# Graph attention over 8192 nodes: unit 0 in 16 transfers, a as one row, moved orders and exp table, chunk 2 normalised by ScalarE

### Which function is being tuned?

```python
# x: (8192, 128) f32, adj: (8192, 8192) int32 of 0 and 1, W: (128, 128), a: (256, 1)
h = jnp.maximum(_layernorm(x, axis=-1), 0.0)
Wh = h @ W
s1 = Wh @ a[:128, 0]
s2 = Wh @ a[128:, 0]
e = leaky_relu(s1[:, None] + s2[None, :], negative_slope=0.2)
attention = softmax(where(adj > 0, e, -9e15), axis=1)
out = x + elu(attention @ Wh)
```

### What was edited?

Unit 0 of adj comes in 16 transfers of a quarter group each, with a semaphore of its own; ScalarE orders group 2 first and group 3 after its first square root. The vector a is brought in as one row and turned by two small matmuls. ScalarE's orders of units 2, 3 and 4 move, and its exp table is loaded by a small activation after the second relu. GpSimd no longer normalises chunk 2; ScalarE does, after the gate of unit 1. On VectorE the z of the first products, the copy of the second products, the statistics of chunk 3 and the seeds of chunks 3 and 4 change places; on PE turns 4 to 7, the products of chunk 2 and the number of warming matmuls.

```diff
@@ -80,7 +80,7 @@
+        a_row = weights[0:1, 0, 0:2 * F]
...
@@ -208,6 +211,15 @@
+        def load_first_unit(eng, group, parts):
+            for b in parts:
+                rows = adj_runs[0][:, b, 0, :, group * RUN:(group + 1) * RUN]
+                eng.dma_start(raw[group * SQ:(group + 1) * SQ, 0, b * 4:(b + 1) * 4, :], rows).then_inc(unit0_in, 16)
+        def landed(band, u):
+            slot = u % RAW_SLOTS
+            return band * (UNITS // RAW_SLOTS * 64) + (u // RAW_SLOTS + (1 if slot else 0)) * 64
...
@@ -235,12 +247,14 @@
                 load_x(sp, 0, group)
-            for k in range(2):
-                sp.dma_start(a21[:, 1 - k:2 - k], a[k * F:(k + 1) * F, :]).then_inc(a_in, 16)
+            sp.dma_start(a_row, a.rearrange("f o -> o f")).then_inc(a_in, 16)
             for k in range(1, EARLY + 1):
                     load_x(sp, k, group)
-            for u in range(RAW_SLOTS):
+            load_first_unit(sp, 0, range(QUAD))
+            load_first_unit(sp, 1, range(QUAD))
+            load_rows(ROWS_BEHIND[0], (0, 1))
+            for u in range(1, RAW_SLOTS):
                 load_unit(sp, 0, u, (0, 1))
...
@@ -349,11 +364,6 @@
             late_variances(EARLY)
-            link(nc.gpsimd.tensor_scalar(mean[:, EARLY * STEPS:(EARLY + 1) * STEPS], late_total[:, :], 0.5, None, ALU.mult))
-            pool.wait_ge(xt_ready, 2)
-            normalise(EARLY, 0)
-            normalise(EARLY, 1)
             for n in range(EARLY + 1, CHUNKS):
...
@@ -411,7 +421,7 @@
                     load_x(act, k, group)
-            load_unit(act, 0, 0, (2, 3))
+            load_first_unit(act, 2, range(QUAD))
...
@@ -449,6 +459,7 @@
             deviations(0)
+            load_first_unit(act, 3, range(QUAD))
             act.wait_ge(norms_done, 1)
...
@@ -458,12 +469,11 @@
             relu(1)
-            load_unit(act, 0, 2, (2, 3))
+            nc.scalar.activation(spare[:, :], identf[:, 0:1], ACT.Exp)
                 def form_gates(band, u):
-                    turn = u // RAW_SLOTS + 1
-                    act.wait_ge(raw_in[u % RAW_SLOTS], band * (UNITS // RAW_SLOTS * 64) + turn * 64)
+                    act.wait_ge(raw_in[u % RAW_SLOTS], landed(band, u))
                     if not isinstance(band, int) or band * UNITS + u >= GATE_SLOTS:
...
@@ -501,7 +511,7 @@
                 def first_words():
-                    act.wait_ge(raw_in[0], 64)
+                    act.wait_ge(unit0_in, UNIT0_PIECES * 16)
                     nc.scalar.activation(gate[:, 0, :, 0:P], raw[:, 0, :, 0:P], ACT.Sign).then_inc(first_gates, 1)
...
@@ -524,19 +534,29 @@
                     first_words()
-                    load_rows(2)
                     exp_rows(0)
                     relu(3)
-                    load_ahead(1)
+                    load_unit(act, 0, 2, (2, 3))
+                    load_rows(2)
+                    load_unit(act, 0, 3, (2,))
                     for u in range(1, UNITS):
+                        if u == 2:
+                            load_unit(act, 0, 4, (2,))
                         form_gates(0, u)
-                        if 2 <= u < UNITS - 1:
+                        if u == 1:
+                            load_unit(act, 0, 3, (3,))
+                        if u == 2:
+                            load_unit(act, 0, 4, (3,))
+                            load_rows(4)
+                        if 3 <= u < UNITS - 1:
                             load_ahead(u)
                             source_factors(3)
+                            normalise(2, 0)
+                            normalise(2, 1)
                             relu(4)
...
@@ -680,11 +701,13 @@
             nc.vector.tensor_copy(wt[:, :], ps[:, 4, 0:P]).then_inc(wt_ready, 1)
+            dve.wait_ge(a_turned, 1)
+            nc.vector.tensor_copy(a21[:, :], ps[:, 5, 0:2]).then_inc(wt_ready, 1)
             for part in range(2):
             dve.wait_ge(wa_done, 1)
-            link(nc.vector.tensor_copy(wext[:, F:FE], ps[:, 5, 0:2]))
+            link(nc.vector.tensor_copy(wext[:, F:FE], ps[:, 6, 0:2]))
             dve.sem_inc(wa_ready, 1)
...
@@ -757,7 +780,7 @@
                 def second_words():
-                    dve.wait_ge(raw_in[0], 64)
+                    dve.wait_ge(unit0_in, UNIT0_PIECES * 16)
                     words = slice(P, 2 * P)
...
@@ -850,14 +873,14 @@
                         if v == 1:
-                            statistics(3, 0)
-                        if v == 3:
-                            statistics(3, 1)
+                            take_products(1)
+                        if v in (3, 5):
+                            statistics(3, v // 2 - 1)
                     turn_ahead(1)
                         weigh_other_half(v)
-                        if v == 1:
+                        if v == STEPS - 1:
                             seeds(3)
...
@@ -882,7 +905,7 @@
                                 take_products(2 * c + v - 3)
-                            if c + 3 < CHUNKS and v == (0 if c == 1 else 1):
+                            if c + 3 < CHUNKS and v == (5 if c == 1 else 1):
                                 seeds(c + 3)
...
@@ -950,11 +973,10 @@
-                second_words()
                 z_of_products(0)
                 z_of_products(1).then_inc(z_ready, 1)
+                second_words()
                 take_products(0)
-                take_products(1)
                 seeds(EARLY)
...
@@ -1053,17 +1075,21 @@
             nc.tensor.transpose(ps[:, 4, 0:P], wext[:, 0:F], identf[:, :]).then_inc(wt_turned, 1)
-            pe.wait_ge(wt_ready, 1)
-            pe.wait_ge(a_in, 32)
-            nc.tensor.matmul(ps[:, 5, 0:2], wt[:, :], a21[:, :], start=True, stop=True).then_inc(wa_done, 1)
+            pe.wait_ge(a_in, 16)
+            for k in range(2):
+                ins = nc.tensor.matmul(ps[:, 5, 1 - k:2 - k], a_row[:, k * F:(k + 1) * F], ones[0:1, 0:1],
+                                       start=True, stop=True)
+            ins.then_inc(a_turned, 1)
+            pe.wait_ge(wt_ready, 2)
+            nc.tensor.matmul(ps[:, 6, 0:2], wt[:, :], a21[:, :], start=True, stop=True).then_inc(wa_done, 1)
             pe.wait_ge(squares_ready, 1)
                 n, odd = g // 2, g % 2
-                if g == 0 or n > EARLY:
-                    pe.wait_ge(xn_act, 1 if g == 0 else 2 * (n - EARLY) + odd)
+                if g == 0 or n >= EARLY:
+                    pe.wait_ge(xn_act, 1 if g == 0 else 2 * (n - EARLY + 1) + odd)
                 else:
...
@@ -1136,21 +1162,23 @@
                 def first_chunk():
-                    pe.wait_ge(wh_ready, 2)
+                    pe.wait_ge(wh_ready, 1)
                     for v in range(STEPS):
+                        if v == QUAD:
+                            pe.wait_ge(wh_ready, 2)
                         if v == 2:
                             products(3)
-                        if v == 6:
-                            turn(4)
                         multiply_half(v, 0, half_ready, half_used)
                     for v in range(STEPS):
-                        if v == 1:
+                        if v == 2:
+                            turn(4)
+                        if v == 4:
                             turn(5)
-                        if v == 6:
+                        if v == 7:
                             products(4)
...
@@ -1161,9 +1189,9 @@
                             n = c + EARLY
-                            if u == 1 and n < CHUNKS:
+                            if u == (3 if c == 1 else 1) and n < CHUNKS:
                                 turn(2 * n)
-                            if u == 5 and n < CHUNKS:
+                            if u == (6 if c == 1 else 5) and n < CHUNKS:
                                 turn(2 * n + 1)
...
@@ -1231,7 +1259,7 @@
                 products(1)
-                warm(16)
+                warm(6)
                 turn_z(0)
```

More of the change, by code:

```diff
@@ L95, in graph_attention @@
         a21 = sb("a21", [P, 2])
+        spare = sb("spare", [P, 1])
         stats = sb("stats", [P, NT, 6])
@@ L145, in graph_attention @@
         raw_in = [sem(f"raw_in{k}") for k in range(RAW_SLOTS)]
+        unit0_in = sem("unit0_in")
+        UNIT0_PIECES = 4 * QUAD
         r_stored, r_in = sem("r_stored"), sem("r_in")
@@ L150, in graph_attention @@
         dve_chain, pool_chain, stats_done = sem("dve_chain"), sem("pool_chain"), sem("stats_done")
-        wt_turned, wt_ready, wa_done, wa_ready = (
-            sem("wt_turned"), sem("wt_ready"), sem("wa_done"), sem("wa_ready"))
+        wt_turned, a_turned, wt_ready, wa_done, wa_ready = (
+            sem("wt_turned"), sem("a_turned"), sem("wt_ready"), sem("wa_done"), sem("wa_ready"))
         squares_ready, norms_done, bias_ready, flag_ready = (
@@ L280, in general_path @@
                     load_rows(k, range(4))
-                for k in range(RAW_SLOTS):
+                sp.wait_ge(unit0_in, UNIT0_PIECES * 16)
+                for k in range(1, RAW_SLOTS):
```

(5 more changed lines are left out.)

### What did one profiled run look like?

One profiled execution on the slowest core, in us unless ns is written; L12 is line 12 of the kernel. 1 busy time (PEld: TensorE's weight loads), 2 busy tenths in 40 slices (PEclk: granted clock), 3 DMA queues, 4 the chain that ended last, 5 costly groups with the idle time before them and its releaser, 6 DMA issues.

```text
span 971.2 us, 20838 instructions
## 1 busy us (share of the span) xinstructions
PE 948.6 (98%) x8429; PEld 944.6 (97%) x8429; DVE 857.2 (88%) x911; ACT 525.1 (54%) x323; POOL 59.9 (6%) x140
## 2 busy tenths in 40 slices
PE   4899999999999999999999999999999999999997
PEld 3899999999999999999999999999999999999997
DVE  4999889899888988899888998889888998889985
ACT  3788654555455555465446545555544644556421
POOL 3764200000000000000000000000000000000000
PEclk9999999999999999999999999999999999999999
DMA  9999999999999999999999999999999999999900
GB/s 251 327 345 340 316 256 296 324 289 352 327 302 292 295 336 302 295 289 307 329 291 295 281 341 300 299 285 291 341 300 291 282 315 320 295 305 275 259 0 25
DMA packets 276947, 280.75 MB, mean 289 GB/s; under 512 B 9696, under 2 KB 272032, under 8 KB 276896
## 3 DMA queue, kind: packets, MB, share of 16 engines
q1 hardware_dynamic: 140272, 143.61, 53.4%
q10 hardware_dynamic: 136624, 136.50, 50.6%
HBM read 275.84 MB, written 4.23 MB: 288 GB/s over the span
## 4 chain that ended last, share of the span: by engine, by line
PE 94%; DVE 2%; DMA 1%; POOL 1%; SPq 1%; issue 0%; ACT 0%; DVEq 0%; POOLq 0%
PE ps L1110 81%; PE ps L1187 12%; DMA raw<-in_adj 1%; PE ps L1082 1%; PE ps L1072 0%; DVE weights L775 0%; POOL big L320 0%; SPq L199 0%; POOL big L319 0%; DVE wh L714 0%; DVE big L757 0%; SPq L208 0%; POOL root L344 0%; DVE stats L652 0%; POOL root L345 0%
## 5 line engine op out<-in xcount | busy, mean ns | idle before, releaser
L1110 PE MATMUL ps<-wh,weights 128*128 (+1 forms) x7040 | 789.3, 275 | 1.1 <-DVE weights L781 1.1
L1110 PEld LDWEIGHTS ps<-wh,weights 128*128 128x128 f32 x7040 | 787.7, 192 | 1.2 <-issue 1.2
L781 DVE SCALAR_TENSOR_TENSOR weights<-big,beta 128x1024 f32<-128x1024 f32 x504 | 632.8, 1275 | 90.9 <-PE ps L1110 78.1
L469 ACT ACTIVATE gate<-raw 128x4096 uint8<-128x4096 int32 x127 | 459.7, 3620 | 355.3 <-DVE big L757 315.3
L757 DVE STREAM_TRANSPOSE big<-gate 128x1024 int32<-128x1024 int32 x128 | 158.5, 1238 | 0.0
L1187 PE MATMUL ps<-wh,weights 128*128 (+1 forms) x1024 | 115.0, 275 | 0.0
L1187 PEld LDWEIGHTS ps<-wh,weights 128*128 128x128 f32 x1024 | 114.6, 192 | 0.2 <-DVE weights L781 0.2
L496 ACT ACTIVATE big<-ps,rden 128x128 f32<-128x128 f32 x56 | 15.3, 384 | 13.6 <-issue 13.6
L1133 PE MATMUL ps<-wh,weights 128*128 128x129 f32 x128 | 16.4, 279 | 2.4 <-DVE weights L775 1.5
L1133 PEld LDWEIGHTS ps<-wh,weights 128*128 128x128 f32 x128 | 15.1, 191 | 3.5 <-DVE weights L775 2.3
L596 ACT ACTIVATE big<-ps,last_rden 128x128 f32<-128x128 f32 x8 | 2.6, 367 | 28.4 <-DVE last_rden L917 28.3
(11 more groups left out here) (103 smaller groups left out, 159.5 us busy)
## 6 DMA issues: line engine op xcount, KB each, us to landing
raw<-in_adj ACTq DMA_DIRECT2D x256, 512.0 KB, 10.7
raw<-in_adj SPq DMA_DIRECT2D x256, 512.0 KB, 11.3
out_x<-obuf SPq DMA_DIRECT2D x28, 128.0 KB, 9.4
big<-r_rows SPq DMA_DIRECT2D x6, 512.0 KB, 15.6
xs<-in_x ACTq DMA_DIRECT2D x16, 128.0 KB, 9.9
xs<-in_x SPq DMA_DIRECT2D x16, 128.0 KB, 10.3
out_x<-obuf SPq DMA_DIRECT2D x6, 64.0 KB, 1.7
out_x<-obuf ACTq DMA_DIRECT2D x2, 64.0 KB, 2.5
```

The source lines that it names most:

```text
L469: nc.scalar.activation(gate[:, u % GATE_SLOTS, :, :], raw[:, u % RAW_SLOTS, :, :], ACT.Sign)\
L781: nc.vector.scalar_tensor_tensor(weights[:, v % WT_SLOTS, :], rbc[:, half, :], beta[:, bass.ds(jt, 1)], turned_bytes[:, chunk, v // QUAD, ...
L1110: ins = nc.tensor.matmul(acc[half][:, t // BANK_TILES, t % BANK_TILES, 0:FD], weights[:, u % WT_SLOTS, t * P:(t + 1) * P], moving, start=s ...
```

### How long did it take before?

| What | Value |
|---|---|
| time of the kernel, median of 3 | 973.78 us |
| profiled execution: its time, its span | 972.9 us, 971.2 us |
| PE, DVE, ACT, POOL busy | 98%, 88%, 54%, 6% |
| PE's share of the chain that ended last | 94% |
| DMA over the span | 280.75 MB, mean 289 GB/s |
| one full weight tile on DVE (L781) | 1275 ns, x504 |
| one turning of a half chunk on DVE (L757) | 1238 ns, x128 |
| one gate on ACT (L469) | 3620 ns, x127 |
| first matmul of chunk 0 on PE (L1133) | 26.67 us after the span's start |

### What did the forecast say?

PE was taken as the limit (94% of the chain), so only its feeding in the first 75 us counted: 3 to 4 us gained, shrunk to about 1 by late seeds, giving 972.5 us, range 969.0 to 976.5.

### What happened to the run time?

New time over old: 1.0061, so slower.

| Kernel | Time, median | Ratio to before, 95% interval |
|---|---|---|
| before | 972.76 us (971.77 to 973.97, 5 runs) | |
| changed | 978.90 us (977.09 to 979.86, 5 runs) | 1.0061 [1.0046, 1.0076] |

The change makes the kernel slower by 0.61%, about 6 us. The profiled execution of the changed kernel took 978.9 us, with a span of 977.2 us (before: 972.9 and 971.2).

A forecast was written before the change was run, and what follows sets the result against it.

The forecast's parts named there:

- unit 0 would be usable at about 18 us: Start of the kernel: fewer bytes of units 1 and 2 in between put unit 0 in place at about 18 us, before 20.97.
- VectorE would bring chunk 1 forward by 3 to 4 us: Between unit 0's landing and chunk 1 on PE (49.51 us): VectorE, almost never idle there, starts chunk 1 3 to 4 us sooner.
- the normalise of chunk 2 on ScalarE has room: On ScalarE between two gates: this 3.2 us normalise fits as long as unit 1 lands by 27 us.
- the late seeds start a serial chain: Chunk 3's seeds start about 41 us; then Newton steps 6.1, normalise 3.2, gate 3.6, turning 1.24, weighing 1.28: weighed at 56.5.
- the sum: The same serial chain for chunk 4, seeds 2.3 us behind chunk 3's weighing: fifth step of chunk 2 at 74.2 against 75.2.
- so 3 to 4 us shrink to about 1: At PE's fifth steps of chunks 1 and 2: the late seeds' chains leave about 1 us of the 3 to 4 gained.
- stalls of 2.5 us in all: PE in chunks 1 and 2: if unit 0 lands no earlier, late seeds stall it about 2.5 us in all, giving 976.5 us.

### Why was the prediction wrong?

**Main cause.** The measured loss of 6 us comes from the late seeds of chunks 3 and 4. With only these two put back, the changed kernel took 973.45 us in place of 978.90 (ratio to before 1.0005 [0.9996, 1.0015]); with only these two moved late, the kernel before took 984.74 us (ratio 1.0126 [1.0108, 1.0144]). Everything else in the change together is worth nothing that was measured. The seeds cost the time in two ways: GpSimd's steps and ScalarE's normalise of chunk 4 came late, and behind that normalise ScalarE ordered a later unit of adj late. How the 5.4 us divide between the two chunks' seeds is less sure: putting back chunk 3's alone gave 977.78 us, chunk 4's alone 974.99 us, the chain of waits of the changed kernel passes through both (the seeds of chunk 3 at 43.82 us, those of chunk 4 at 60.20), and part of the difference between such executions is PE's clock (below).

**That unit 0 would be usable at about 18 us** was nearly right: 18.85 us against 20.97, and PE's first matmul of chunk 0 came at 23.28 against 26.67, 3.4 us earlier. Which part of the change did this was not tried.

**That VectorE would bring chunk 1 forward by 3 to 4 us** is the first step that failed: it came forward by 0.56 us, from 49.51 to 48.95. The prediction counted VectorE's work and took the later units as given. Unit 1 landed at 27.75 us (28.16 before) and unit 3 at 42.59 us (42.37 before), so VectorE waited three times for a gate, 4.9 us in all between 24 and 50 us, where the kernel before shows no such wait. The start of chunk 1 lies 6.36 to 6.37 us behind the landing of unit 3 in the changed kernel (42.59 to 48.95) and in three variants of it (43.38 to 49.75, 43.13 to 49.49, 44.25 to 50.61): that is gate, turning and one weighing in a row. Before, it lay 7.14 us behind, so there were only 0.8 us to be had without an earlier unit 3. That the landing sets the start is read from these four; no run brought unit 3 in earlier. The one that tried, by ordering ScalarE's part of unit 4 later, brought it in 0.9 us later (44.25 against 43.38).

**That the normalise of chunk 2 on ScalarE has room** as long as unit 1 lands by 27 us: it landed at 27.75 us, and the gate of unit 2 then came at 36.74 us, after VectorE wanted it (a wait of 1.27 us, one of the three). Giving this normalise back to GpSimd, with the seeds early, measured 975.06 us against 973.45 in another set, no gain; the gate of unit 2 stayed at 37.47 us there, since PE's turn of chunk 2 had moved behind the same place. Whether a normalise on ScalarE costs anything by itself stays open.

**That the late seeds start a serial chain through GpSimd, normalise, gate, turning and weighing** was right as a mechanism and too small in size. For chunk 3 the gate was forecast to be over at 53.9 us and was over at 55.68. Its seeds were to start at about 41 us and started at 43.62: before, VectorE began the step in front of their new place at 46.15, and less the 3 to 4 us hoped for that is already 42 to 43 (an estimate), without its waits for gates. For chunk 4 the sum put the fifth step of chunk 2 at 74.2 us; it came at 77.36 (75.2 before). Two terms were short. The seeds started at 60.01 us, not at 58.8. And GpSimd's Newton steps, counted as in the sum from the last seed operation, took 7.9 us (60.20 to 68.07), not 6.1: small operations that start 0.28 us apart when VectorE is idle (66.42 to 67.84 us) or turns a gate (61.70 to 62.55) start 1.2 us apart while it weighs (62.83 to 66.42). The Trainium skill, "SBUF — State Buffer", section "Who interferes with whom", says that a VectorE instruction with two SBUF inputs contends with a GpSimd instruction that reads SBUF. The weighing reads two, and this trace agrees.

**That the cost ends at PE's next weighed step, "so 3 to 4 us shrink to about 1"**, is the step that decided the sign. ScalarE's program also holds orders of adj. Behind the blocked normalise stood the order of unit 8: it left at 68.27 us instead of 63.11, 5.2 us late, and landed at 84.20 instead of 76.87, 7.3 us late. The extra 2.1 us fit a dry queue: with nothing of ScalarE's under way the DMA moved 206 GB/s from 69 to 75 us, against 343 with both queues at work, which is 2.4 us of moving lost (an estimate from these two rates). The chain of waits passes through exactly this order. In PE's time, 2.2 us were lost by the fifth step of chunk 2 (77.36 against 75.16), through GpSimd, the normalise and the gate, and 3.25 more by the second step of chunk 3 (89.98 against 84.53), behind the landing of unit 8. No run moved this order alone; its part is read from the chain. The prediction looked at what waits for the normalise's data and not at what stands behind it in the same program.

**The range of 969.0 to 976.5** had its upper end from stalls of 2.5 us in all; the chain through the DMA was not in it, and the measured time lies 2.4 us above.

**PE's clock** was not in the sum at all. After 2.79 us of idle time before chunk 1 the changed kernel's granted clock was 0.79 of full from 50 to 55 us, and its first 48 matmuls took 7.12 us; with both seeds early it stayed at 1.00 after 2.57 us of idle time, and 48 took 5.60. In the changed kernel's profiled execution these 1.5 us are not part of the loss: its chain of waits passes through no matmul between 36 and 89 us, and PE waited again for weights at 77.36 (1.23 us) and for the turn at 89.98 (1.97 us), so that faster matmuls in chunk 1 would have made these waits longer. In the kernel with only chunk 3's seeds put back, where no such wait followed, 2.9 us of slow matmuls stand beside a span 2.9 us longer than with both put back.

### What carries over to other kernels?

When an instruction moves later, list everything behind the waits that it feeds, the orders of transfers on that engine too: here a block of 5.2 us became a landing 7.3 us late, because the queue ran dry meanwhile. An earlier first transfer is worth only what the landing of the next units allows; compare the landing times of all units that the next stage needs before counting compute time saved. And where the gain and the price are both a few microseconds, undo the smallest part of the change first: the two lines that mattered here made up the whole loss, and the rest showed no effect beyond the noise.

### What did the runs show of the hardware?

- Two queues at work moved more than one. With only SyncE's at work the DMA moved 206 GB/s (changed kernel, 69 to 75 us) and 209 GB/s (ScalarE's part of unit 4 ordered later, 42 to 50 us), with almost only ScalarE's 211 GB/s (changed kernel, 78 to 81 us, 548 of 596 packets); with both it moved 343 GB/s (kernel before, 69 to 75 us), for the same kind of transfer (512 KB, packets of about 1 KB), while the shown share of the engines was full in all of them. The two queues also fill different partitions here, 32 to a transfer, and no run tells the one from the other. The Trainium skill, "DMA: Bandwidth & Descriptors", section "Issuing engines are not separate DMA queues", says that issuing from several engines only saves the sequencer's time; for these transfers the measurement differs, and the measurement decides.
- A transfer starts to move long after its order while the other queue is busy. ScalarE's order of 68.27 us had moved almost nothing by 75 us (30 packets of 1147 on its queue from 69 to 75, then 125 in the next microsecond), and that of 44.25 us in the kernel with unit 4 ordered later nothing by 50 us (9 packets of 1595 from 42 to 50, then 105 from 51 to 52). The queue need not be empty at the order: in the kernel before, an order of 35.16 us, when ScalarE's queue still moved some 175 packets in a microsecond, was followed by 17 packets from 38 to 39 us, 8 from 39 to 40 and 151 only from 41 to 42. From order to movement it was 5 to 7 us in all three.
- Idle times of PE that differ by little ended in different clocks: after 2.57 us it stayed at 2.4 GHz, after 2.79 us the granted clock was 0.79 from 50 to 55 us, and after 2.92 us it was 0.50, the 1.2 GHz level, in the same stretch, which cost 2.9 us for 48 matmuls. The idle time alone does not order them: after 3.35 us, in the kernel with unit 4 ordered later, the first 48 took 7.24 us, less than the 8.46 after 2.92.
